# A graph network on one core: lists packed on chip and stored by one DMA, ranks on two engines, gathers reordered

## The chip, the cores and the metric

The kernel runs on one core of one Trainium2 chip. The metric is the device time of one execution in microseconds. Before the change it is 6000.78 us, the median of 3 runs (5998.92 to 6002.14). Lower is better.

## The reference

The input is a graph with 3125 nodes of 64 features and 103125 edges (100000 random ones, both directions, and a loop at each node), sorted by destination. Two networks run one after the other over the same edges, each added to its input and normalized:

```
def _sage_conv(x, src, dst, Wl, Wr, b, n_nodes):          # 3 layers, relu between them
    msgs = x[src]
    summed = segment_sum(msgs, dst, n_nodes)
    cnt = segment_sum(ones, dst, n_nodes)
    agg = summed / maximum(cnt, 1.0)[:, None]
    return agg @ Wl + x @ Wr + b

def _transformer_conv(h, src, dst, ...):                   # 4 layers, 8 heads of 16
    q, k, v = (h@Wq.T+bq)[dst], (h@Wk.T+bk)[src], (h@Wv.T+bv)[src]
    alpha = sum(q * k, axis=-1) / sqrt(16)
    ex = exp(alpha - segment_max(alpha, dst)[dst])
    a = ex / (segment_sum(ex, dst)[dst] + 1e-16)
    out = segment_sum(a * v, dst)
    x_r = h @ Ws.T + bs
    beta = sigmoid(concat([out, x_r, out - x_r]) @ Wbeta.T)
    return beta * x_r + (1 - beta) * out

x = _layernorm(x + L0(x));  x = _layernorm(x + L1(x))      # L1: each layer with layer norm and a 128-512-128 gelu block
```

## The kernel before, in words

The nodes are sorted by their number of edges and cut into T = 25 tiles of 128 positions, one node per partition. The edges of a tile are cut into chunks of CH = 8 slots per node; there are 116 chunks in this input. Where the largest number of edges is at most 64 (it is here), the second of two branches runs, and this text speaks of it alone.

**Preparation.** TensorE makes a histogram of the destinations (L1313). From it each node gets a key (its edges times 4096 and a part that makes it unique), an offset of its run of edges, and a count. VectorE makes the *rank* of each node, the number of larger keys: for each of 25 tiles one instruction compares 3200 keys with the 128 keys of a column and sums (L657 to L661). GpSimd then scatters the records of each tile by rank to `posrec` (L484 to L486), SyncE loads the sorted records back as `posn` (L365), VectorE splits the biases in three bf16 parts in the meantime (L670 to L685), and makes `meta`, the first chunk of each tile (L686 to L711). GpSimd gathers the features of the sorted nodes to `x0` (L491 to L493) and then 64 slots of source numbers for each node to `raw64` (L571 to L573).

**Lists and counts.** `build_counts` on VectorE (L757 to L795) makes of `raw64` the list of sources, `slot_list`, in which empty slots hold the number DUMMY, and the high and low parts of each source, `halves`. TensorE turns these, ScalarE copies them to `halvesT`. Then for 13 pairs of tiles and four quarters each VectorE builds one-hot tiles (L791), TensorE multiplies them (L1354, 32 products a round), ScalarE copies the product to one of two buffers `cq` (L1139), and SyncE stores it to `counts` (L439). In SyncE's program the stores of the list, one for each chunk (L431 to L435), stand ahead of the stores of the counts. The three first layers (L1374) then multiply the counts with the features, which need no gather.

**Layers.** In the four layers of the second network SyncE loads the ids of a chunk (`ids<-slot_ids`, L411) to one of NB = 4 buffers, GpSimd gathers for each slot of 128 nodes a row of 264 floats, keys and values (L524), VectorE makes scores and weighted values (L930 to L955), TensorE sums them (L1461). At the end of every five tiles `gated_parts` (L1001) divides by the sum of the weights.

The order of the work is the order in which each engine's code is written; engines meet by semaphores alone. `wait_count` is a wait and a step of a counter. `drain` waits for the engine's own writes. DMAs from SyncE are issued in its order.

## Time and profile before

| | us |
|---|---|
| median of 3 runs | 6000.78 |
| the profiled execution | 6016.33 |
| its span | 6014.5 |
| PE busy | 3010.6 (50%) |
| DVE busy | 3164.7 (53%) |
| ACT busy | 1210.5 (20%) |
| POOL busy | 3533.4 (59%) |

In the profile PE is TensorE's matmuls, PEld its weight loads, DVE VectorE, ACT ScalarE, POOL GpSimd, SP SyncE; a q behind a name is the engine's sequencer. L660 is line 660 of the kernel. Busy times are those of one execution, taken with the profiler on. PE's busy time says little of how much it achieves, since matmuls are pipelined. The four layers take about the last four fifths of the span; POOL alone issues 3432 gathers there. The chain that ended last names POOL for 29% of the span and "issue", the time between two instructions in which an engine waits for nothing, for 28%.

### The profile page before, as it was taken

The numbers are of one execution on the slowest core, as the hardware profiler recorded it, in microseconds if no ns is written. First come the engines' busy times: TensorE is split into PE (matmuls) and PEld (weight loads), VectorE is DVE, ScalarE is ACT, GpSimd is POOL, SyncE is SP. The second block draws the span as 40 slices with busy tenths as digits, with TensorE's granted clock in tenths as the row PEclk, the third lists the DMA queues.
The fourth block names the chain that finished last, engine by engine and source line by source line (L and its number), as shares of the span: only waits on it lengthen the run. The fifth ranks groups of instructions, "written<-read, shape, count | busy, mean of one in ns | idle before, by whom it ended". The sixth has DMA issues, their size and how long they took to land.

```text
span 6014.5 us, 99269 instructions
## 1 busy us (share of the span) xinstructions
PE 3010.6 (50%) x15853; PEld 2674.8 (44%) x15854; DVE 3164.7 (53%) x5727; ACT 1210.5 (20%) x2554; POOL 3533.4 (59%) x3690
## 2 busy tenths in 40 slices
PE   6015976744445455344554563445545534455554
PEld 6015976523444454343544442444444434444443
DVE  4722533325566566356565653565666445665664
ACT  0002310111122223111222231112222311122222
POOL 0220011057777776677777756777777577777773
PEclk9999998856667666665666776656676756666676
DMA  1001245334443443444434434444344244443441
GB/s 56 3 11 47 74 169 187 113 80 106 108 109 100 108 108 91 88 106 107 109 101 107 108 80 97 106 107 107 103 108 107 75 102 107 108 106 104 107 105 39
DMA packets 286736, 580.17 MB, mean 96 GB/s; under 512 B 148699, under 2 KB 151225, under 8 KB 278630
## 3 DMA queue, kind: packets, MB, share of 16 engines
q0 software_dynamic: 174384, 481.78, 31.4%
q1 hardware_dynamic: 112206, 97.12, 5.4%
q14 instruction: 137, 1.12, 0.1%
q8 instruction: 9, 0.15, 0.0%
HBM read 540.35 MB, written 39.48 MB: 96 GB/s over the span
## 4 chain that ended last, share of the span: by engine, by line
POOL 29%; issue 28%; POOLq 13%; PE 12%; DMA 6%; DVE 6%; DVEq 2%; SPq 2%; ACT 1%; ACTq 1%
POOL pool_a L524 27%; POOLq L308 9%; PE psum L1354 4%; DMA pool_a<-kvtab,ids 3%; DMA ids<-slot_ids 2%; PE psum L1374 2%; PE psum L1313 1%; DVE pool_a L660 1%; POOLq L538 1%; PE psum L1425 1%; POOLq L540 1%; PE psum L1461 1%; POOLq L542 1%; SPq L435 1%; PE psum L1445 1%
## 5 line engine op out<-in xcount | busy, mean ns | idle before, releaser
L524 POOL DMA_INDIRECT pool_a<-kvtab,ids x3432 | 3279.5, 956 | 1163.3 <-issue 1049.1
L1461 PE MATMUL psum<-wv,ident 128*128 x8352 | 1829.5, 405 | 2204.2 <-DVE wv L955 2193.4
L1461 PEld LDWEIGHTS psum<-wv,ident 128*128 128x128 f32 x8352 | 1716.0, 302 | 2353.7 <-issue 2353.3
L930 DVE TENSOR_TENSOR prod<-pool_a,psum 128x1024 f32<-128x1024 f32 x464 | 566.0, 1220 | 1228.4 <-SPq L396 1144.1
L1206 ACT ACT_TABLE_LOAD x384 | 492.7, 1283 | 1902.2 <-DVE delta L940 1813.0
L950 DVE TENSOR_TENSOR wv<-pool_a,psum 128x1088 f32 x464 | 597.3, 1287 | 169.4 <-issue 169.4
L936 DVE TENSOR_REDUCE score<-prod 128x1088 f32 x464 | 597.4, 1288 | 104.1 <-issue 104.1
L554 POOL DMA_INDIRECT xtab<-pool_b,posn x50 | 47.9, 959 | 625.3 <-DVEq L737 619.4
L554 POOL DMA_INDIRECT kvtab<-pool_b,posn x100 | 103.3, 1033 | 340.1 <-ACTq L1174 306.9
L1206 ACT ACTIVATE expo<-delta x464 | 121.9, 263 | 756.8 <-DVE delta L940 752.6
L1445 PE MATMUL psum<-turned_work,w 128*128 128x128 f32 x800 | 153.2, 354 | 174.5 <-ACT turned_work L1162 174.5
L1445 PEld LDWEIGHTS psum<-turned_work,w 128*128 128x128 f32 x800 | 133.4, 253 | 198.2 <-issue 198.2
L1374 PE MATMUL psum<-pool_a,arena 100*128 100x192 bf16 x1920 | 183.3, 251 | 67.1 <-DVEq L807 63.5
L1354 PE MATMUL psum<-arena 128*100 128x64 bf16 x832 | 146.1, 347 | 128.7 <-ACTq L1141 124.6
L1374 PEld LDWEIGHTS psum<-pool_a,arena 100*128 100x128 bf16 x1920 | 175.7, 146 | 68.8 <-issue 68.8
L1354 PEld LDWEIGHTS psum<-arena 128*100 128x100 bf16 x832 | 143.8, 263 | 129.2 <-issue 129.2
L791 DVE TENSOR_TENSOR arena<-pool_a,arena 128x3200 bf16<-128x3200 bf16 (+1 forms) x52 | 77.0, 1521 | 196.4 <-PE psum L1354 187.8
L485 POOL DMA_INDIRECT posrec<-rec,rank_i x25 | 29.2, 1169 | 250.3 <-DVEq L668 242.9
L938 DVE TENSOR_REDUCE score<-score x464 | 106.5, 229 | 119.5 <-issue 119.5
L1425 PE MATMUL psum<-wqkvs,turned_work 128*128 (+1 forms) x250 | 169.1, 764 | 0.0
L1139 ACT CAST pool_b<-psum 100x512 bf16<-100x512 f32 x208 | 106.5, 597 | 307.2 <-PE psum L1354 175.9
L948 DVE COPY psum<-expo 128x64 f32 x464 | 105.6, 228 | 117.8 <-ACTq L1208 67.0
(217 smaller groups left out, 3002.4 us busy)
## 6 DMA issues: line engine op xcount, KB each, us to landing
pool_a<-kvtab,ids POOLq DMA_INDIRECT x3432
arena<-counts SPq DMA_DIRECT2D x60, 800.0 KB
counts<-pool_b SPq DMA_DIRECT2D x52, 400.0 KB
pool_a<-counts SPq DMA_DIRECT2D x15, 800.0 KB
ids<-slot_ids SPq DMA_DIRECT2D x464, 4.0 KB
pool_a<-xtab SPq DMA_DIRECT2D x3, 800.0 KB
slot_ids<-pool_b SPq DMA_DIRECT2D x116, 4.0 KB, 1.4
pool_a<-natural SPq DMA_DIRECT2D x1, 1600.0 KB, 6.3
```

What stands on the lines that cost most here:

```text
L308: first_id = eng.value_load(ids[0:1, u, s:s + 1], min_val=0, max_val=DUMMY)
L524: pool.indirect_dma_start(rows[:, u, s, :], None, table, bass.IndirectOffsetOnAxis(ap=ids[:, u, s:s + 1], axis=0)).then_inc(rows_ld[u], 16)
L554: pool.indirect_dma_start(table, bass.IndirectOffsetOnAxis(ap=posn[:, t, 0:1], axis=0), rows[:, t, :], None).then_inc(stored, 16)
L930: nc.vector.tensor_tensor(prod[:, :, :, 0:DH], kv[:, bass.ds(u, 1), :, 0:HID].rearrange("p u s (h d) -> p (u s) h d", d=DH), q_t.rearrange ...
L936: nc.vector.tensor_reduce(score[:, this, :, 0:CH].rearrange("p a h s -> p s (a h)"), prod[:, :, :, :], AX.X, ALU.add)
L950: nc.vector.tensor_tensor(wv[:, bass.ds(v, 1), 0:CH, :].rearrange("p a s (h w) -> p (a s) h w", w=VW), kv[:, bass.ds(u, 1), :, HID:KV].rea ...
L1206: nc.scalar.activation(expo[:, v, :, :].rearrange("p a h s -> p (a h s)"), delta[:, v, :, :].rearrange("p a h s -> p (a h s)"), ACT.Exp)
L1354: mm = nc.tensor.matmul(psum[4 * (v % 2) + d // DB][0:HI, d % DB * 2 * LO:(d % DB + 1) * 2 * LO], hots[v % 2][0][:, :, d], hots[v % 2][1][ ...
L1374: mm = nc.tensor.matmul(p_big[i][:, 0:3 * D], cnt[i][:, :, b], x3[:, b, :, :].rearrange("a c f -> a (c f)"), start=(b == 0), stop=(b == LO ...
L1425: nc.tensor.matmul(p_wide[bank][:, :], hT[:, i * P:(i + 1) * P], wqkvs[:, bass.ds(layer, 1), :], start=False, stop=True).then_inc(S["proj_ ...
L1445: mm = nc.tensor.matmul(p_wide[bank][:, c * P:(c + 1) * P], w1[:, c * P:(c + 1) * P], h1T[:, i * P:(i + 1) * P], start=True, stop=True)
L1461: mm = nc.tensor.matmul(p_acc[:, 0:HEADS * VW], ident[:, :], wv[:, bass.ds(g % 2, 1), s, :], start=(s == 0), stop=(s == CH))
```

## The change

- **Ranks on two engines.** VectorE makes the ranks of the even tiles, ScalarE those of the odd ones, by the sum of the signs of (key - own key): half of that sum and half of 3199 is the number of larger keys. Each rank is made an integer at once, and GpSimd scatters tile by tile as ranks come, in place of all after the last.
- **Slots first.** GpSimd gathers `raw64` before `x0`. VectorE's copy of `x0` moves behind `build_counts`.
- **The list.** `slot_ids` is laid out by partition, then chunk, in place of chunk, then partition. VectorE packs the list itself: a loop over the 25 tiles writes 64 slots at the place of the tile's first chunk, each tile over the unused end of the one before. One DMA stores it. The loop stands behind the last work on the halves, ahead of the wait for `halvesT`.
- **Nodes without edges.** A factor `has_edges`, 0 or 1, multiplies the reciprocal of the sum of weights in `gated_parts`.

```
+    ACT_RANKS = tuple(t for t in range(T) if t % 2)
-        slot_ids = dram("slot_ids", (GMAX + NB, P, CH), I32)
+        slot_ids = dram("slot_ids", (P, GMAX + NB, CH), I32)
+        less_key = sb("less_key", [P, T])
+        compared = pool_a[:, 2 * NP + 3 * P:2 * NP + 3 * P + NP // 2].bitcast(BF16)
-        SL = (T * SS + (NB - 1) * CH)
+        SL = (T + 1) * SS
...
@@ SyncE: feed (ids of a chunk), lists_and_counts
-                            sp.dma_start(ids[:, u, :], slot_ids[bass.ds(g + u, 1), :, :].rearrange("a p s -> (a p) s")).then_inc(ids_ld[u], 16)
+                            sp.dma_start(ids[:, u, :], slot_ids[:, bass.ds(g + u, 1), :].rearrange("p a s -> p (a s)")).then_inc(ids_ld[u], 16)
...
                 sp.wait_ge(S["lists_ready"], 1)
-                with sp.Fori(0, T) as t:
-                    lo = base(sp, t)
-                    with sp.Fori(lo, base(sp, t + 1)) as g:
-                        at = (t * SS + (g - lo) * CH).with_bounds(min_val=0, max_val=SL - CH)
-                        sp.dma_start(slot_ids[bass.ds(g, 1), :, :].rearrange("a p s -> (a p) s"), slot_list[:, bass.ds(at, CH)]).then_inc(S["lists_st"], 16)
+                sp.dma_start(slot_ids[:, 0:SL // CH, :].rearrange("p g s -> p (g s)"), slot_list).then_inc(S["lists_st"], 16)
...
-                wait_count(sp, S["lists_st"], total * 16)
+                sp.wait_ge(S["lists_st"], 16)
@@ GpSimd
             for t in range(T):
+                if t in ACT_RANKS:
+                    pool.wait_ge(S["rank_act"], ACT_RANKS.index(t) + 1)
+                else:
+                    pool.wait_ge(S["rank_dve"], t + 1 - sum(a < t for a in ACT_RANKS))
                 pool.indirect_dma_start(posrec, bass.IndirectOffsetOnAxis(ap=rank_i[:, t:t + 1], axis=0),
                                         rec[:, t, :], None).then_inc(S["rec_st"], 16)
...
-            for t in range(T):
-                pool.indirect_dma_start(x0[:, t, :], None, xtab,
-                                        bass.IndirectOffsetOnAxis(ap=posn[:, t, 0:1], axis=0)).then_inc(S["xgath"], 16)
             pool.wait_ge(S["meta_ready"], 1)
...
+            def features_in():
+
+                for t in range(T):
+                    pool.indirect_dma_start(x0[:, t, :], None, xtab,
+                                            bass.IndirectOffsetOnAxis(ap=posn[:, t, 0:1], axis=0)).then_inc(S["xgath"], 16)
...
                 for t in range(T):
                     pool.indirect_dma_start(raw64[:, t, :], None, runs,
                                             bass.IndirectOffsetOnAxis(ap=posn[:, t, 1:2], axis=0)).then_inc(S["raw64_ld"], 16)
+                features_in()
@@ VectorE: ranks
-            for t in range(T):
-                if t:
-                    dve.drain()
-                nc.vector.tensor_scalar(greater, keys_bc, nat_col[:, 0, t:t + 1], 0.0, ALU.is_gt, ALU.add,
-                                        accum_out=rank_f[:, t:t + 1])
+            nc.vector.tensor_scalar(less_key[:, :], nat_col[:, 0, :], -1.0, None, ALU.mult)
+            dve.drain().then_inc(S["less_ready"], 1)
...
-            dve.drain()
-            nc.vector.tensor_copy(rank_i[:, :], rank_f[:, :])
             dve.drain().then_inc(S["rec_ready"], 1)
+            for t in range(T):
+                if t not in ACT_RANKS:
+                    nc.vector.tensor_scalar(greater, keys_bc, nat_col[:, 0, t:t + 1], 0.0, ALU.is_gt, ALU.add,
+                                            accum_out=rank_f[:, t:t + 1])
+                    dve.drain()
+                    nc.vector.tensor_copy(rank_i[:, t:t + 1], rank_f[:, t:t + 1])
+                    dve.drain().then_inc(S["rank_dve"], 1)
@@ VectorE: build_counts
-                nc.vector.memset(slot_list[:, T * SS:SL], DUMMY)
+                nc.vector.memset(slot_list, DUMMY)
...
-                nc.vector.tensor_tensor(slot_list[:, 0:T * SS].rearrange("p (t s) -> p t s", s=SS), slot_f, slot_v, ALU.add)
-                dve.drain().then_inc(S["lists_ready"], 1)
...
                 dve.drain().then_inc(S["halves_ready"], 1)
+                with dve.Fori(0, T) as t:
+                    at = (base(dve, t) * CH).with_bounds(min_val=0, max_val=SL - SS)
+                    nc.vector.tensor_tensor(slot_list[:, bass.ds(at, SS)], slot_f[:, bass.ds(t, 1), :].rearrange("p t s -> p (t s)"),
+                                            slot_v[:, bass.ds(t, 1), :].rearrange("p t s -> p (t s)"), ALU.add)
+                    dve.drain()
+                dve.drain().then_inc(S["lists_ready"], 1)
                 dve.wait_ge(S["halvesT_ready"], PAIRS)
@@ VectorE: gated_parts
                 nc.vector.reciprocal(rden[:, :, :], rden[:, :, :])
                 dve.drain()
+                nc.vector.tensor_tensor(rden[:, :, :], rden[:, :, :], has_edges[:, ts].unsqueeze(2).to_broadcast((P, G, HEADS)), ALU.mult)
+                dve.drain()
@@ ScalarE, ahead of all else
+            act.wait_ge(S["nat_ldb"], 16)
+            act.wait_ge(S["less_ready"], 1)
+            for t in ACT_RANKS:
+                nc.scalar.activation(compared, keys_bc, ACT.Sign, bias=less_key[:, t:t + 1], accum_out=rank_f[:, t:t + 1])
+                act.drain()
+                nc.scalar.activation(rank_i[:, t:t + 1], rank_f[:, t:t + 1], ACT.Copy, scale=0.5, bias=0.5 * (NP - 1))
+                act.drain().then_inc(S["rank_act"], 1)
```

VectorE at the ranks, before (pool_a holds the keys, rec the records of the nodes):

```order
L655 COPY nat_col<-psum 128x75 [waits nat_turned,nat_ldb]
L660 TENSOR_SCALAR pool_a,rank_f<-pool_a,nat_col 128x3200 x25
L662 COPY rec<-node_i 128x25
L663 CAST rec<-nat_col 128x25
L664 CAST rec<-nat_col 128x25
L665 COPY rec<-node_i 128x25
L667 CAST rank_i<-rank_f 128x25
L670 MEMSET ones_rows 3x128
```

And now:

```order
L664 COPY nat_col<-psum 128x75 [waits nat_turned,nat_ldb]
L666 TENSOR_SCALAR less_key<-nat_col 128x25
L668 COPY rec<-node_i 128x25
L669 CAST rec<-nat_col 128x25
L670 CAST rec<-nat_col 128x25
L671 COPY rec<-node_i 128x25
L675 TENSOR_SCALAR pool_a,rank_f<-pool_a,nat_col 128x3200
L678 CAST rank_i<-rank_f 128x1
```

The record copies moved ahead of the ranks; each rank is followed by its own copy, 13 pairs in all, and the biases' work (L670 before) follows the last.

VectorE at the end of the work on the halves and before the first one-hot tiles (the two of 128x3200 and 128x2048), before (pool_b holds the list, arena the halves):

```order
L774 TENSOR_SCALAR pool_a<-pool_a 128x1600
L776 CAST arena<-pool_a 128x1600
L777 TENSOR_SCALAR pool_a<-pool_a 128x1600
L779 CAST arena<-pool_a 128x1600
L783 TENSOR_SCALAR arena<-arena 128x13x64
L784 COPY pool_a<-iota 128x3200
L787 UNCONDITIONAL_BRANCH [waits halvesT_ready]
L787 ISA
L791 ISA [waits hot2_used]
```

And now:

```order
L794 COPY pool_a<-iota 128x3200
L796 UNCONDITIONAL_BRANCH
L796 ISA
L292 TENSOR_LOAD meta
L292 ISA x2
L798 ISA x2
L798 TENSOR_TENSOR pool_b<-pool_a 128x64
L796 REGISTER_ALU
L796 COMPARE_AND_BRANCH
L803 UNCONDITIONAL_BRANCH [waits halvesT_ready]
```

Between the last copy and the wait for halvesT_ready there is now a loop with a read of meta, register steps and an add of 64 columns; the program passes it 25 times.

SyncE at the lists, before (cq_ready is ScalarE's word that a buffer of counts is full):

```order
L433 UNCONDITIONAL_BRANCH
L433 ISA
L435 ISA
L435 DMA slot_ids<-pool_b 128x8
L433 REGISTER_ALU
L433 COMPARE_AND_BRANCH
L431 REGISTER_ALU
L431 COMPARE_AND_BRANCH
L436 UNCONDITIONAL_BRANCH
L436 ISA
L439 ISA [waits cq_ready]
L439 DMA counts<-pool_b 100x2x1024
```

And now:

```order
L435 DMA slot_ids<-pool_b 128x1664 [waits lists_ready]
L436 UNCONDITIONAL_BRANCH
L436 ISA
L439 ISA [waits cq_ready]
L439 DMA counts<-pool_b 100x2x1024
```

The loops over tiles (L431) and chunks (L433) went; the first store of counts stands right behind the one store of the list.

## Rows read from the trace of the kernel before

**Rows 1.** Stretches: length, busy (count) of PE, PEld, DVE, ACT, POOL, clock, DMA.

```profile
152.00:244.00 92.00, 0.00 (x0) 0.00 (x0) 89.50 (x56) 0.00 (x0) 0.00 (x0) 1.00 0.00 0
244.00:287.00 43.00, 0.04 (x1) 0.04 (x1) 15.21 (x17) 0.00 (x0) 29.37 (x26) 1.00 0.06 3
...
401.00:525.00 124.00, 0.00 (x0) 0.00 (x0) 2.96 (x2) 1.88 (x4) 0.00 (x0) 1.00 0.08 9
525.00:788.00 263.00, 261.35 (x1536) 261.20 (x1536) 136.17 (x92) 99.72 (x196) 0.00 (x0) 1.00 0.26 76
```

**Rows 2.** Order of time at the ranks: start, length in us, instruction, idle before.

```profile
152.45 3.55 DVE L660 TENSOR_SCALAR_CACHE_REDUCE pool_a<-pool_a,nat_col 128x3200 f32<-128x3200 f32 x1
...
243.93 0.18 DVE L667 CAST rank_i<-rank_f 128x25 int32<-128x25 f32 x1
244.28 0.17 DVE L670 MEMSET ones_rows<- 3x128 bf16 x1 [0.17 <-issue]
244.44 1.13 POOL L485 DMA_INDIRECT posrec<-rec,rank_i  x1 [242.94 <-DVEq L668]
```

**Rows 3.** Order of time, from the bias split to DVE's read of posn.

```profile
259.87 0.41 DVE L679 CAST triw<-wv 1x512 bf16<-1x512 f32 x1
...
280.01 0.96 POOL L485 DMA_INDIRECT posrec<-rec,rank_i  x1 [0.30 <-issue]
...
286.61 0.18 DVE L687 CAST off_pos<-posn 128x25 f32<-128x25 int32 x1 [26.32 <-DMA posn<-posrec]
```

**Rows 4.** Groups by line: two widths of ScalarE's activation.

```profile
L1234 ACT ACTIVATE hs<-h 128x640 f32<-128x640 f32 x5 | 3.7, 736 | 1.6 <-issue 1.6
...
L1206 ACT ACTIVATE expo<-delta x464 | 121.9, 263 | 756.8 <-DVE delta L940 752.6
```

**Rows 5.** Order of time: last step of meta, POOL's two sets of gathers.

```profile
289.29 0.14 DVE L710 TENSOR_SCALAR meta<-meta_i 1x1 int32<-1x1 int32 x1
...
318.08 0.94 POOL L572 DMA_INDIRECT pool_a<-src_run,posn  x1 [0.30 <-issue]
...
348.82 0.94 POOL L572 DMA_INDIRECT pool_a<-src_run,posn  x1 [0.30 <-issue]
351.71 0.99 DVE L760 TENSOR_SCALAR pool_a<-pool_a 128x1600 f32<-128x1600 int32 x1 [31.46 <-DMA pool_a<-src_run,posn]
```

**Rows 6.** Order of time: a memset, then lists, halves and counts.

```profile
0.98 0.73 DVE L594 MEMSET pool_b<- 128x806 int32 x1 [0.86 <-PEq L1561]
...
358.56 1.82 DVE L772 TENSOR_TENSOR pool_b<-pool_a 128x1600 int32<-128x1600 f32 x1
...
362.34 155.53 SPq L435 DMA_DIRECT2D slot_ids<-pool_b  x116
...
367.06 7.60 PE L1346 MATMUL psum<-ident,arena 128*128 128x128 f32 x26 [78.24 <-DVEq L785]
...
375.53 2.96 DVE L791 TENSOR_TENSOR arena<-pool_a,arena 128x3200 bf16<-128x3200 bf16 x2 [8.56 <-ACT arena L1128]
...
378.79 5.66 PE L1354 MATMUL psum<-arena 128*100 128x64 bf16 x32 [4.13 <-DVE arena L791]
...
525.34 5.66 PE L1354 MATMUL psum<-arena 128*100 128x64 bf16 x32 [124.58 <-ACTq L1141]
...
781.07 5.62 PE L1354 MATMUL psum<-pool_a 128*100 128x64 bf16 x32
```

**Rows 7.** Order of time in a layer: DVE's product behind reads of meta.

```profile
1611.39 1.22 DVE L930 TENSOR_TENSOR prod<-pool_a,psum 128x1024 f32<-128x1024 f32 x1 [1.09 <-issue]
```

**Rows 8.** One line's instructions: count, least, median, most in ns.

```profile
L1006 DVE TENSOR_SCALAR rden<-acc x20: 183/194/249, 1605.5 to 5925.7; 128x40 f32<-128x40 f32 x20
```
```profile
L933 DVE TENSOR_SCALAR prod<-ids x464: 212/330/473, 1263.8 to 5914.0; 128x64 f32 x155
```

**Rows 9.** POOL's waits in the layers: in total, times, longest in us.

```profile
POOL pool_a L524 <- issue: 1044.2, 3382, 3.7
POOL pool_a L524 <- DMA ids<-slot_ids: 114.2, 44, 10.0
```

More of the change, by code:

```diff
@@ L107, in build @@
         inv_cnt = sb("inv_cnt", [P, T])
+        has_edges = sb("has_edges", [P, T])
         chunks_f = sb("chunks_f", [32, 4])
@@ L269, in build @@
         names = """const_pool const_dve dst_free dst_ld src_ld zero_st hot_ready hot_used hist_done pre_ready pre_done
-            nat_ready nat_st nat_ld nat_ldb nat_turned rec_ready rec_st pos_ld deg_ready degT_done cnt_ready base_done
+            nat_ready nat_st nat_ld nat_ldb nat_turned rec_ready less_ready rank_dve rank_act rec_st pos_ld deg_ready degT_done cnt_ready base_done
             meta_ready run_ready raw_in ids_ready ids_stored xgath x_ready x_st w_ld catp catt catc mm_done out_ready
@@ L422, in lists_by_chunk @@
                         wait_count(sp, S["ids_ready"], g + (u + 1))
-                        sp.dma_start(slot_ids[bass.ds(g + u, 1), :, :].rearrange("a p s -> (a p) s"), ids_out[:, u, :]).then_inc(ids_st[u], 16)
+                        sp.dma_start(slot_ids[:, bass.ds(g + u, 1), :].rearrange("p a s -> p (a s)"), ids_out[:, u, :]).then_inc(ids_st[u], 16)
                     for u in range(NB):
@@ L573, in _ @@
                                             bass.IndirectOffsetOnAxis(ap=posn[:, t, 1:2], axis=0)).then_inc(S["raw64_ld"], 16)
+                features_in()
                 with pool.Fori(0, LS - 1) as layer:
@@ L690, in _ @@
             nc.vector.tensor_scalar(inv_cnt[:, :], deg_pos[:, :], 1.0, None, ALU.max)
+            nc.vector.tensor_scalar(has_edges[:, :], deg_pos[:, :], 1.0, None, ALU.min)
             dve.drain()
@@ L862, in _, with features @@
             dve.drain()
-            dve.wait_ge(S["xgath"], 16 * T)
-            nc.vector.tensor_copy(xp.rearrange("p t d -> p (t d)"), x0[:, :, :].rearrange("p t d -> p (t d)"))
+            def features():
+                dve.wait_ge(S["xgath"], 16 * T)
+                nc.vector.tensor_copy(xp.rearrange("p t d -> p (t d)"), x0[:, :, :].rearrange("p t d -> p (t d)"))
+                dve.drain()
             total = chunk_total(dve)
-            dve.drain()
             with dve.If(base(dve, 1) > SC):
+                features()
                 mask_by_chunk()
@@ L873, in _ @@
                 build_counts()
+                features()
                 sage_by_counts()
@@ L1010, in gated_parts @@
                 dve.drain()
+                nc.vector.tensor_tensor(rden[:, :, :], rden[:, :, :], has_edges[:, ts].unsqueeze(2).to_broadcast((P, G, HEADS)), ALU.mult)
+                dve.drain()
                 for i in range(G):
```

## Prediction

> **What bounds the kernel now.** I read the table of stretches first, then the order of time of the first 800 us, then the chain of waits and POOL's waits in the rest. The program has two parts. From about 1250 us to the end it is four layers of gathers, which the change touches only through two small edits. Before that lie the preparation and the three summing layers, and there the stretches show engines that idle in turn: from 152 to 244 us only DVE works (89.5 of 92 us), from 244 to 287 us POOL scatters (29.4 of 43), and from 401 to 525 us no compute engine does more than 3 us of work in 124 [rows 1]. So the preparation is one chain: ranks on DVE, scatters on POOL, two sets of gathers on POOL, the list stores on SP, the counts on PE. An edit to any link of it moves the end one for one, as long as nothing else comes late.
>
> **Ranks and scatters.** Before, 25 rank instructions of 3.55 us run from 152.45 us; with the drain between them one starts every 3.65 us ((243.93 - 152.45) / 25). rank_i is written at 243.93 and the first scatter is issued at 244.44 [rows 2]. The 25 scatters take until 280.01, and their landing and the load of posn bring DVE's copy of it to 286.61 [rows 3]. Now DVE makes 13 ranks, ACT 12. A DVE rank gets a copy of one column and a drain more: the copy of 25 columns and its drain took 243.93 to 244.28, 0.35 us, a smaller one less; I take 0.25 us, so 3.9 us for each. With the key's negation and the four record copies moved ahead (0.18 us each, largely overlapped, about 0.6 us with their drains) DVE starts at 153.1 and ends at 153.1 + 13 x 3.9 = 203.8 us. ACT: no row shows a 3200 wide activation. Two rows give the slope: 736 ns at 640 columns and 263 ns at 72 make 0.83 ns a column, so 2.9 us at 3200 [rows 4]; with reading the sum, a small copy and drains about 3.5, and 12 x 3.5 + 1.3 for the table load = 43 us, done by 196. Bounds: it decides only above 4.1 us each; at DVE's own price of 3.55 plus 0.5 it still doesn't. POOL needs 1.25 us for a scatter, a pair of ranks takes 3.9, so only one scatter is left after the last rank. It is issued at 204.2 instead of 280.01, and posn is there at 204.2 + (286.61 - 280.01) = 210.8.
>
> What is late next: the bias split. It stands behind the ranks on DVE, and took from 244.28 to the last cast at 259.87 + 0.41, 16 us, hidden beside the scatters [rows 3]. Now its cover is gone: DVE reads posn at 203.8 + 16.2 = 220.0. So this step brings 286.6 - 220.0 = 66.6 us, not the 76 that the scatters alone would.
>
> The rank instruction passes 3200 columns in 3.55 us, 1.11 ns each, while the plain copy and tensor_scalar of 1600 columns pass one in 0.62 ns [rows 5]: the rank form doesn't run at the double pace. The Trainium skill (SBUF — State Buffer, Who interferes with whom) says that tensor_scalar in a two port mode shuts GpSimd out of writing descriptors, but not the form that writes out its accumulator; by that, scatters run freely beside ranks. If they were shut out, only one would pass between two ranks; that is a rival below.
>
> **Slots gathered first.** The chain from DVE's copy of posn to meta took 2.9 us (286.61 to the last step at 289.29 + 0.14, with its drain) [rows 3, 5]. Before, POOL issued the 25 feature gathers meanwhile and after, from 286.84 to 318.08, and only then the slot gathers. Now POOL waits for meta (222.9), reads three values (about 0.5 us each with their branches, about 2.4 in all) and issues the first slot gather at 225.3. The 25 took 318.08 to 348.82; at 0.94 us and 0.30 of issue each, 24 x 1.25 = 30. Then 2.9 us to DVE's first instruction on them: 351.71 before, 225.3 + 30 + 2.9 = 258.2 now, 93.5 us earlier [rows 5]. The feature gathers follow from 256.5 to about 288 and are needed only at DVE's copy behind the counts: hidden.
>
> **Preparing the counts.** From 351.71 to the first transpose at 367.06 it is 15.35 us. The list add (1.82 + 0.1) goes out, the memset of the list grows from 24 to 1664 columns (0.73 us for 806, so 1.4): 14.85, and 0.3 for meeting POOL's gathers. The transposes start at 273.4, the halves are ready 8.5 us later as before (367.06 to 375.53) [rows 6].
>
> Now the DVE loop over 25 tiles stands before the first one-hot build. No row shows it. The nearest: in the layers, between a memset and the next product, DVE reads one value of meta and does a few register steps: 1.09 us of idle [rows 7]. An iteration has that, an add of 64 columns (0.23 us; another form of that size took 0.21 at least [rows 8]), a drain, and a counting step with a branch: I take 1.65 us, 41 us in all. Bounds: 1.0 us if register work runs ahead of the engine (25 us), and 1.65 plus a full POOL gather of 0.95 each time (65 us) if adds wait for POOL's port. The transposes cover 8.5 of it, the rest is new on the path: the first one-hot build goes to 273.4 + 41.2 + 0.2 = 314.8 (before 375.53).
>
> **One store for the lists.** 116 stores from SP took 155.5 us from 362.34. SP's counts stores stand behind them in its program; ACT has two buffers for counts, so after four rounds everything waited: PE from 401 to 525.34, 124.6 us [rows 1, 6]. Now one store of 852 KB is issued at about 315 and can be moving until 325, when the first counts store is due. That one has room: a round of PE is 5.44 us, ACT has to wait for a store of two rounds before. The stall is gone, and I see nothing that takes its place: in the 48 rounds from 525 to 788 PE was busy 261.35 of 263 us while DVE had 136 and ACT 100.
>
> PE starts at 314.8 + 3.26 = 318.1 and needs 52 rounds: the pace is (781.07 - 525.34)/47 = 5.441, so 51 x 5.441 + 5.62 = 283.1, and ends at 601.2. Before it ended at 781.07 + 5.62 = 786.7. **The sum so far is 185.5 us.** It is 124.6 (stall) + 60.7 (first build 375.5 to 314.8), to the rounding. What follows up to 1250 us is unchanged and comes 185.5 us earlier.
>
> **Layers.** The multiplication by has_edges is 128x40 with a drain, 20 times; the like takes 0.19 us [rows 8], so 0.25 each: at most 5 us, nothing at least, since DVE has pauses between chunks. POOL pauses 1044.2 us in 3382 times for nothing but issue, and waits for ids only 44 times, 114.2 us [rows 9]. The ids rows now lie 414,336 bytes apart instead of 32; number and size of the pieces (128 of 32 bytes) stay. With four buffers a load is issued long before POOL needs it; I take 0 and keep 0 to 44 x 0.3 = 13 us. Together +3.
>
> The profiled execution took 6016.33 us with a span of 6014.5, the median of the runs is 6000.78. Span after: 6014.5 - 185.5 + 3 = 5832; the median moves by the same 182.5: **5818 us**, 3.0% less.
>
> **Rivals.** (1) *Gathers in the way of DVE.* The feature gathers now run beside DVE's preparation and its list loop. For it: beside POOL's gathers the same small DVE instruction took 212 to 473 ns [rows 8]. Against: that is 0.26 us, and 25 times 0.26 is 7. Only if every add waits for a whole gather, 24 us: 5842. (2) *The loop is cheap.* If its register reads run ahead, 1.0 us an iteration, 16 us less: 5802. (3) *Ranks shut out the scatters.* One passes per DVE rank, 12 are left over at 203.8, 12 x 1.25 = 15 us, posn at 226 instead of 220: 5824. The rank form's pace of 1.11 ns a column, against 0.62 of the plain forms, speaks against it. (The Trainium skill, SBUF — State Buffer, Who interferes with whom, gives this blocking for the forms at double pace.) (4) *The layers give some back*: zeroing, ids and chance each at their upper ends, 5 + 13 + a few: 5840. (5) *Slower than before.* Each ids load touches 128 far places in memory. If that delayed each of 464 chunks by 1 us with nothing to hide it, 464 us would be added: 6001 - 185 + 464 = 6280. It decides from 185/464 = 0.4 us for every chunk. For it: all 464 loads have the new layout. Against: POOL's gathers fetch random rows already and a wait was seen only 44 times. That the change doesn't do what it says would show in the stall staying at 124 us; the order of SP excludes it.
>
> **How the numbers follow.** Forecast 0.72, rival 1 0.09, rival 2 0.07, rival 3 0.04, rival 4 0.05, rival 5 0.03. The forecast's own range is 5803 to 5833. The loop's bounds and the layers widen it to 5795 to 5850; outside lie rival 5 and the ends of the others. A measurement of this kernel tells some 0.2% (12 us) from none. All cases but the fifth save over 150 us, so faster 0.97; the fifth gives 0.01 to no change and 0.02 to slower.
>
> **What would show it.** In the profile after: the last DVE rank near 204 us; DVE's read of posn about 16 us behind it, not behind the posn load; the first slot gather near 225; DVE at its loop from about 273 to 314 while PE and ACT are idle behind it (if it ends before 300, rival 2; after 330, rival 1); one store of the list; no gap in PE over some us between 318 and 601; the layers as long as before within 20 us. The prediction is wrong if PE still pauses in the counts (then a store is late, not its issue), or if POOL's waits for ids grow well over 114 us.

## The result, and the profile after

The changed kernel took 5823.48 us, median of 4 runs (5816.06 to 5830.34); the kernel before, run beside it, 6001.25 us (5998.92 to 6002.14). The ratio is 0.9704, with a 95% interval of 0.9687 to 0.9721: 3.0% faster. The forecast was 5818 us, in a range of 5795 to 5850. The profiled execution took 5830.34 us with a span of 5828.5; before, the span was 6014.5.

First the preparation in order of time (start, length in us, engine and line, instruction, and in brackets the idle time before it with what ended it). Lines are those of the changed kernel.

```profile
152.67 3.55 DVE L675 TENSOR_SCALAR_CACHE_REDUCE pool_a<-pool_a,nat_col 128x3200 f32<-128x3200 f32 x1 [0.16 <-issue]
152.94 2.96 ACT L1136 ACTIVATE pool_a<-pool_a,less_key 128x3200 bf16<-128x3200 f32 x1
...
156.37 2.96 ACT L1136 ACTIVATE pool_a<-pool_a,less_key 128x3200 bf16<-128x3200 f32 x1
156.59 3.55 DVE L675 TENSOR_SCALAR_CACHE_REDUCE pool_a<-pool_a,nat_col 128x3200 f32<-128x3200 f32 x1
...
194.07 0.20 ACT L1138 ACTIVATE rank_i<-rank_f 128x1 int32<-128x1 f32 x1 [0.38 <-issue]
...
203.40 0.15 DVE L678 CAST rank_i<-rank_f 128x1 int32<-128x1 f32 x1
...
203.86 0.96 POOL L489 DMA_INDIRECT posrec<-rec,rank_i  x1 [1.71 <-DVEq L679]
...
206.18 0.39 SPq L369 DMA_DIRECT2D posn<-posrec  x1
...
219.32 0.41 DVE L690 CAST triw<-wv 1x512 bf16<-1x512 f32 x1
...
219.90 0.18 DVE L698 CAST off_pos<-posn 128x25 f32<-128x25 int32 x1 [0.17 <-issue]
...
222.66 0.14 DVE L722 TENSOR_SCALAR meta<-meta_i 1x1 int32<-1x1 int32 x1
228.90 0.98 POOL L580 DMA_INDIRECT pool_a<-src_run,posn  x1 [24.07 <-issue]
...
258.89 0.94 POOL L580 DMA_INDIRECT pool_a<-src_run,posn  x1 [0.30 <-issue]
...
261.84 0.99 DVE L772 TENSOR_SCALAR pool_a<-pool_a 128x1600 f32<-128x1600 int32 x1 [39.04 <-DMA pool_a<-src_run,posn]
...
277.34 7.61 PE L1376 MATMUL psum<-ident,arena 128*128 128x128 f32 x26 [55.17 <-DVEq L795]
...
278.46 0.23 DVE L798 TENSOR_TENSOR pool_b<-pool_a  x1 [1.21 <-issue]
...
314.94 0.23 DVE L798 TENSOR_TENSOR pool_b<-pool_a  x1 [1.29 <-issue]
315.43 0.38 SPq L435 DMA_DIRECT2D slot_ids<-pool_b  x1
315.89 2.96 DVE L807 TENSOR_TENSOR arena<-pool_a,arena 128x3200 bf16<-128x3200 bf16 x2 [0.73 <-issue]
...
319.15 5.66 PE L1384 MATMUL psum<-arena 128*100 128x64 bf16 x32 [34.20 <-DVE arena L807]
...
596.63 5.62 PE L1384 MATMUL psum<-pool_a 128*100 128x64 bf16 x32
```

These rows stand beside [rows 2, 3, 5, 6]. Two engines now make ranks at once, one every 3.92 us on DVE and one every 3.43 on ACT. DVE's read of posn carries only 0.17 us of idle time, where it had waited 26.32 us for the load [rows 3]: posn is back early and DVE itself is late, with the last cast of the bias split just ahead. And ahead of the first counting matmul stand 34.20 us in which PE waits for DVE: the loop at L798.

Then the stretches (length; busy time and count of PE, PEld, DVE, ACT, POOL; clock; DMA), to be held against [rows 1]:

```profile
152.00:204.00 52.00, 0.00 (x0) 0.00 (x0) 48.80 (x44) 40.02 (x37) 23.29 (x25) 1.00 0.02 1
204.00:262.00 58.00, 0.77 (x5) 0.28 (x5) 16.73 (x28) 0.00 (x0) 26.00 (x28) 1.00 0.11 17
262.00:318.00 56.00, 7.39 (x26) 3.93 (x26) 21.93 (x41) 4.84 (x13) 28.39 (x24) 1.00 0.10 28
318.00:603.00 285.00, 283.10 (x1664) 282.96 (x1664) 152.71 (x104) 105.10 (x206) 0.00 (x0) 1.00 0.26 74
```

From 318 to 603 us PE is busy for 283.10 of 285 us: the empty stretch of 124 us is gone, and nothing stands in its place. POOL's waits in the layers (in total, times, longest), answering to [rows 9]:

```profile
POOL pool_a L531 <- issue: 1049.1, 3385, 3.6
POOL pool_a L531 <- DMA ids<-slot_ids: 96.2, 47, 5.6
```

[Rows 9] leave out the first gathers of the layers. Over the whole span the kernel before paused 1049.1 us for issue as well, in 3388 times.

The last round of counts, at 596.63, ends at 596.63 + 5.62 = 602.3 us; before it ended at 786.7. That is 184.4 us of the 186.0 us by which the two spans differ, so 1.6 us remain for all that follows.

### The profile page after: what moved, and what is told of

It reads as the page before. It is cut to its first block, busy times and chain, and to the rows that moved or that the text cites. A ratio compares the mean times of both kernels' runs of the same rounds, so it can differ in the third digit from the quotient of the medians.

```text
span 5828.5 us, 98656 instructions
## 1 busy us (share of the span) xinstructions
PE 3000.8 (51%) x15853; PEld 2664.8 (46%) x15854; DVE 3127.7 (54%) x5761; ACT 1250.5 (21%) x2590; POOL 3534.5 (61%) x3690
## 4 chain that ended last, share of the span: by engine, by line
POOL 28%; issue 27%; PE 13%; POOLq 13%; DMA 7%; DVE 6%; DVEq 4%; ACT 2%; ACTq 1%; SPq 0%
POOL pool_a L531 27%; POOLq L312 9%; PE psum L1384 5%; DMA pool_a<-kvtab,ids 3%; DMA ids<-slot_ids 2%; PE psum L1404 2%; PE psum L1343 2%; POOLq L545 1%; PE psum L1455 1%; POOLq L547 1%; PE psum L1491 1%; POOLq L549 1%; DVE score L957 1%; DVE pool_a L675 1%; DVEq L956 1%
## 5 line engine op out<-in xcount | busy, mean ns | idle before, releaser
L531 POOL DMA_INDIRECT pool_a<-kvtab,ids x3432 | 3282.1, 956 | 1145.2 <-issue 1049.1
L1491 PE MATMUL psum<-wv,ident 128*128 x8352 | 1807.1, 402 | 2207.8 <-DVE wv L976 2203.9
L1491 PEld LDWEIGHTS psum<-wv,ident 128*128 128x128 f32 x8352 | 1695.6, 299 | 2356.7 <-issue 2356.3
L1384 PE MATMUL psum<-arena 128*100 128x64 bf16 x832 | 146.1, 347 | 34.2 <-DVE arena L807 34.2
L1243 ACT COPY acc<-psum 128x136 f32<-128x136 f32 x100 | 27.3, 273 | 620.3 <-PE psum L1491 620.3
L961 DVE TENSOR_TENSOR delta<-score x464 | 108.5, 234 | 76.7 <-issue 36.6
```

The costliest lines, as they stand in the source:

```text
L531: pool.indirect_dma_start(rows[:, u, s, :], None, table, bass.IndirectOffsetOnAxis(ap=ids[:, u, s:s + 1], axis=0)).then_inc(rows_ld[u], 16)
L1384: mm = nc.tensor.matmul(psum[4 * (v % 2) + d // DB][0:HI, d % DB * 2 * LO:(d % DB + 1) * 2 * LO], hots[v % 2][0][:, :, d], hots[v % 2][1][ ...
L1491: mm = nc.tensor.matmul(p_acc[:, 0:HEADS * VW], ident[:, :], wv[:, bass.ds(g % 2, 1), s, :], start=(s == 0), stop=(s == CH))
```

## The experiments

Each edit is made to the changed kernel unless it says otherwise. A step is judged by where it stands in the trace. The total is a weaker witness: the same code gave profiled spans of 5828.5 and 5807.1 us, and both had the first counting matmul at 319.1. So where it matters a total is held against both measurements of the changed kernel, 5823.48 us and its repeat, 5827.98 us.

**The changed kernel again (a0_after_again)**

> The changed kernel once more, for its own spread: the first four runs of it lay between 5816 and 5830 us, those of before between 5999 and 6002. If the layers' new ids layout makes its time vary, these runs spread over more than 10 us again; if those four were chance, they spread over 5 us. Median 5815 to 5832 by either.

Measured: 5827.98 us (5808.92 to 5833.32), with the kernel before at 6013.25 beside it, ratio 0.9694 [0.9679, 0.9709]. The gain repeats, and the changed kernel does spread over more than 10 us, but so did the kernel before here (6002.23 to 6024.68), so the spread doesn't speak for the new layout. In the trace the ranks come 0.4 us later, GpSimd's pause before the first slot gather is 3.21 instead of 3.56 us, and from that gather to the counts all stands in the same places to 0.1 us. The 21 us between the two spans lie behind the counts. What moves them is open.

**The list stores back on SP (e1_sp_loop)**

```diff
-                sp.dma_start(slot_ids[:, 0:SL // CH, :].rearrange("p g s -> p (g s)"), slot_list).then_inc(S["lists_st"], 16)
+                with sp.Fori(0, T) as t:
+                    lo = base(sp, t)
+                    with sp.Fori(lo, base(sp, t + 1)) as g:
+                        at = (t * SS + (g - lo) * CH).with_bounds(min_val=0, max_val=SL - CH)
+                        sp.dma_start(slot_ids[:, bass.ds(g, 1), :].rearrange("p a s -> p (a s)"), slot_list[:, bass.ds(at, CH)]).then_inc(S["lists_st"], 16)
...
+                nc.vector.tensor_tensor(slot_list[:, 0:T * SS].rearrange("p (t s) -> p t s", s=SS), slot_f, slot_v, ALU.add)
...
-                with dve.Fori(0, T) as t:
```

> One part undone: the list is made by one add again and stored by 116 DMAs from SP in a loop, in the new layout; all else as changed. My theory: SP's loop blocks the counts stores again. First list store at about 272.5 us, PE's resumption 163 us behind it as before the change (362.34 to 525.34), at 435.5, 48 rounds of 5.44 follow, so the counts end 94 us later than in the changed kernel: 5918 us. Rival (the stall had another cause, the memory that counts are written to): no gap in PE, and without the DVE loop about 30 us less than the changed kernel, 5793.

Measured: 5923.02 us, ratio 0.985 [0.9831, 0.9869]; 99.5 us over the changed kernel, 95.0 over its repeat. SP and PE in order of time:

```profile
272.98 155.65 SPq L439 DMA_DIRECT2D slot_ids<-pool_b  x116
...
289.95 5.66 PE L1384 MATMUL psum<-arena 128*100 128x64 bf16 x32 [4.12 <-DVE arena L807]
...
436.25 3.96 PE L1384 MATMUL psum<-arena 128*100 128x64 bf16 x22 [124.32 <-ACTq L1171]
```

Both sides of the exchange are seen: without DVE's loop the counts start 29.2 us earlier, and the stall of 124.3 us is back. 124.3 - 29.2 = 95.1 us, and the counts end 95.3 us later (697.6 against 602.3), where 94 had been expected. So the packed list is worth about 95 us net.

**All ranks on DVE (e2_ranks_dve)**

```diff
-    ACT_RANKS = tuple(t for t in range(T) if t % 2)
+    ACT_RANKS = ()
```

> One part undone: all 25 ranks on DVE, still scattered tile by tile; all else as changed. Theory: the ranks are the path and a rank with its copy takes 3.92 us, so the last is at 152.7 + 98.1 = 250.8 instead of 203.7: 47 us more, 5871 us. Rival (POOL's scatters or the split hide a part): under 35 us more.

Measured: 5872.93 us, ratio 0.9768 [0.9751, 0.9786], 49 us over the changed kernel and 45 over its repeat. The first counting matmul comes at 366.80 us instead of 319.15, 47.65 later:

```profile
366.80 5.66 PE L1377 MATMUL psum<-arena 128*100 128x64 bf16 x32 [34.21 <-DVE arena L807]
```

**Features gathered first (e3_features_first)**

```diff
+            for t in range(T):
+                pool.indirect_dma_start(x0[:, t, :], None, xtab,
+                                        bass.IndirectOffsetOnAxis(ap=posn[:, t, 0:1], axis=0)).then_inc(S["xgath"], 16)
             pool.wait_ge(S["meta_ready"], 1)
...
-                features_in()
```

> One part undone: the 25 feature gathers ahead of the slot gathers again; all else as changed. Theory: the feature gathers now start when posn has landed, at about 210.6, while DVE still splits biases, so 10 to 12 us of their 31 are hidden and the wait and code fetch before the first slot gather (222.8 to 228.9) too; the first slot gather comes at 241.9 instead of 228.9, and DVE's preparation saves 1 us since POOL is quiet beside it: 12 us more, 5835. Rival (the order is worth all its 25 gathers): 31 us more, 5854.

Measured: 5846.95 us, ratio 0.9725 [0.9707, 0.9742], 23 us over the changed kernel and 19 over its repeat. POOL in order of time:

```profile
210.60 0.97 POOL L496 DMA_INDIRECT x<-xtab,posn  x1 [5.59 <-DMA posn<-posrec]
211.88 1.94 POOL L496 DMA_INDIRECT x<-xtab,posn  x1 [0.30 <-issue]
...
245.74 0.95 POOL L576 DMA_INDIRECT pool_a<-src_run,posn  x1 [0.31 <-issue]
```

The slot gathers start 16.8 us later than in the changed kernel (245.74 against 228.90), and counting starts 16.7 us later. So the order of the two sets is worth 16.7 us, not the 31 that the feature gathers take: they could begin at 210.60, beside the bias split, and used the 18 us for which POOL otherwise waits. It lies between the two expectations, nearer the lower one of 12 us. That one counted the early start, but with gathers at their undisturbed pace: four of them took 1.60 to 2.46 us, 3.8 us more in all.

**Only the layout of slot_ids, in the kernel before (e4_layout_only)**

```diff
-        slot_ids = dram("slot_ids", (GMAX + NB, P, CH), I32)
+        slot_ids = dram("slot_ids", (P, GMAX + NB, CH), I32)
...
-                            sp.dma_start(ids[:, u, :], slot_ids[bass.ds(g + u, 1), :, :].rearrange("a p s -> (a p) s")).then_inc(ids_ld[u], 16)
+                            sp.dma_start(ids[:, u, :], slot_ids[:, bass.ds(g + u, 1), :].rearrange("p a s -> p (a s)")).then_inc(ids_ld[u], 16)
```

> The kernel before with the new layout of slot_ids alone (the SP loop stores each chunk's rows 414,336 bytes apart, the layers load them so). Theory: the layout costs nothing in the layers; the ratio to before is 0.998 to 1.003. Rival (loads of 128 far rows are slower and POOL waits for ids): at 0.4 us for each of 464 loads 186 us more, ratio 1.03, and POOL's waits for ids grow over 200 us from 114.

Measured: 6003.29 us against 6005.8 of the kernel before, ratio 0.9996 [0.9986, 1.0006]. The rival that could have made the kernel slower is refuted; POOL's waits for ids were 114.2 us with the old layout [rows 9], and with the new one:

```profile
POOL pool_a L524 <- DMA ids<-slot_ids: 98.3, 52, 5.8
```

**Without the zeroing (e5_no_zeroing)**. This kernel leaves out the multiplication by has_edges.

```diff
-                nc.vector.tensor_tensor(rden[:, :, :], rden[:, :, :], has_edges[:, ts].unsqueeze(2).to_broadcast((P, G, HEADS)), ALU.mult)
-                dve.drain()
```

> The changed kernel without the multiplication by has_edges in the layers; it leaves out the zeroing of nodes without edges. Theory: it costs 0 to 5 us, so 5818 to 5828 beside 5823 to 5828 of the changed kernel; by time alone it may not be told from nothing, since the layers of one kernel differ by some 8 us a layer between runs. Rival (it is on the path at all 20 places with its drain and a delay of POOL behind it, over 0.5 us each): more than 10 us less.

Measured: 5818.0 us (5812.63 to 5832.55), ratio 0.9684 [0.9667, 0.9701]. Its interval overlaps with the changed kernel's. The time is 5.5 us below the first runs of the changed kernel and 10.0 below the repeat, so "more than 10 us" isn't supported, and nothing closer can be told from the totals. In the changed kernel's trace the multiplication is 20 instructions of 0.20 us, 4.1 us of DVE in all without the drains. The zeroing costs little or nothing; its size on the path can't be told.

**List additions inside the counting loop (e6_list_in_counts)**

```diff
-                with dve.Fori(0, T) as t:
...
                     for v in range(4):
+                        if v == 0:
+                            with dve.If(k > 0):
+                                list_tile((2 * k - 1).with_bounds(min_val=0, max_val=T - 1))
+                        if v == 1:
+                            list_tile((2 * k).with_bounds(min_val=0, max_val=T - 1))
                         wait_count(dve, S["hot2_used"], 4 * k + (v + 1))
```

The store of the list moves behind SP's stores of the counts, and the second one-hot tile to the place of raw64.

> The changed kernel with the list loop taken off the path: one or two tiles of the list are made in each pass of the counts loop, where DVE waits for PE, the second one-hot tile moves to the place of raw64, and the one store of the list goes out behind the counts. Theory: the first one-hot build follows the transposes at about 286 instead of 315.9 and PE keeps its 5.44 us a round: 30 us less, 5795. Rival (a list tile of 1.5 us does not fit in DVE's pause of 2.5 us a round and slows PE's rounds): under 20 us less, and PE's counts take over 290 us.

Measured: 5791.19 us (5787.94 to 5799.27), ratio 0.9646 [0.9625, 0.9667]. DVE and PE in order of time:

```profile
289.22 5.66 PE L1395 MATMUL psum<-arena 128*100 128x64 bf16 x32 [4.42 <-DVE arena L816]
290.02 0.23 DVE L776 TENSOR_TENSOR pool_b<-pool_a  x1 [1.09 <-issue]
...
566.70 5.62 PE L1395 MATMUL psum<-pool_a 128*100 128x64 bf16 x32
```

Counting starts 29.9 us earlier and still takes 283 us (289.22 to 572.32): the additions sit in DVE's pauses there.

**The bias split behind meta (e7_split_late)**

```diff
-            nc.vector.memset(ones_rows[:, :], 1.0)
...
             dve.wait_ge(S["pos_ld"], 16)
...
+            nc.vector.memset(ones_rows[:, :], 1.0)
```

> The changed kernel with the bias split moved behind meta, beside the slot gathers. Theory A: the split is the last thing before posn is read, so the first slot gather comes 9.7 us earlier (posn read at 210.3 instead of 219.9) and the end with it: 5816. Theory B: the same, but the split's casts and memsets keep POOL from issuing, as beside the first feature gathers of the run with features first, where four gathers took 1.6 to 2.5 us instead of 0.95: the slot gathers take 4 us longer, 5 to 6 us remain: 5820.

Measured: 5815.95 us (5809.34 to 5823.07), ratio 0.9684 [0.9662, 0.9705]. That is theory A's number, but from the total alone the theories can't be told apart. From the trace they can, in order of time:

```profile
210.19 0.18 DVE L682 CAST off_pos<-posn 128x25 f32<-128x25 int32 x1 [6.61 <-DMA posn<-posrec]
...
218.89 1.53 POOL L580 DMA_INDIRECT pool_a<-src_run,posn  x1 [14.06 <-issue]
...
219.97 2.35 DVE L722 TENSOR_TENSOR turned_work<-turned_work,bias_rows 1x2112 f32<-1x2112 f32 x1
220.73 2.43 POOL L580 DMA_INDIRECT pool_a<-src_run,posn  x1 [0.30 <-issue]
...
223.00 1.25 DVE L718 CAST tri<-turned_work 1x2112 bf16<-1x2112 f32 x1
223.46 1.61 POOL L580 DMA_INDIRECT pool_a<-src_run,posn  x1 [0.30 <-issue]
...
256.62 0.99 DVE L773 TENSOR_SCALAR pool_a<-pool_a 128x1600 f32<-128x1600 int32 x1 [27.36 <-DMA pool_a<-src_run,posn]
```

DVE now reads posn as soon as it is loaded and the first slot gather goes out 10.0 us earlier, but the check of the slots comes only 5.2 us earlier (256.62 against 261.84). Five gathers beside the split took 1.53 to 2.45 us instead of 0.94. That is theory B: half of the gain is lost to contention, though theory B also blamed the memsets, and the three large ones end before the first gather. Each slow gather ends 0.81 to 0.86 us after the DVE instruction that was running when it began: 223.16 behind 222.32, 225.07 behind 224.25. DVE itself keeps its pace (2.35 and 1.25 us, as in the changed kernel).

**GpSimd's branch turned round (e9_pool_branch)**

```diff
-            with pool.If(base(pool, 1) > SC):
+            with pool.If((SC + 1) - base(pool, 1) > 0):
```

The bodies of the two paths change places.

> The changed kernel with the condition of GpSimd's branch turned round, so that the gathers of the path which is taken stand right behind the branch and not behind the code of the other path. In the changed kernel GpSimd waits for nothing that the profile shows from 225.34 to 228.90 us before its first slot gather. Theory A (the pause is the engine fetching its instructions behind a far jump): the first slot gather goes out at about 225.4 us, the check of the slots on VectorE starts at 258.3 instead of 261.84 us, and the time falls by 3.5 us to about 5820 us. Theory B (the pause is the start of the gather itself, a first use of this kind of transfer with these tables): the first gather stays at 228.9 us and the time at 5823 us. The trace decides, since 3.5 us is below what the times of a few runs tell apart.

Measured: 5816.58 us (5815.35 to 5829.7), ratio 0.9693 [0.9678, 0.9708]. That is 6.9 us under the changed kernel and 11.4 under its repeat, too little to be told from their spread; the trace decides. The chain of waits of the changed kernel, and behind it that of this one:

```profile
225.34 3.56 issue
228.90 0.98 POOL pool_a L580
```

```profile
225.69 0.74 issue
226.44 0.97 POOL pool_a L572
```

The pause shrinks from 3.56 to 0.74 us. From meta's last step to the check of the slots it is 259.35 - 222.88 = 36.47 us, against 39.18. The repeat has 38.76 us there. So the jump costs 2.3 to 2.7 us on the chain. Theory B is refuted, and theory A's 3.5 us was about 1 us too high; that the engine fetches instructions in the pause is argued, not shown.

**The list, the ranks and the hidden split (e8_all_three)**, on the kernel with the list in the counts. SyncE's two loads of the split biases move behind the counts as well:

```diff
-    ACT_RANKS = tuple(t for t in range(T) if t % 2)
+    ACT_RANKS = tuple(t for t in range(T) if t % 2 or t == T - 1)
...
                 features()
+                split_biases()
                 sage_by_counts()
```

> The changed kernel with three further edits: the 25th rank goes to ScalarE (12 on VectorE, 13 on ScalarE), the split of the biases runs on VectorE behind the counts, where it has to wait for the features anyway, and the additions of the slot list run one tile at a time inside the counting loop with the store of the list behind the counts. Theory A (each edit gives what the traces have shown, and they add up): the last rank ends about 2.7 us earlier (the 13th on ScalarE at 200.7 us against 203.4), the read of the positions no longer waits for the split (9.7 us in the run with the split late) and the gathers stay at 0.94 us since nothing of VectorE runs beside them, so that the check of the slots starts at 261.84 - 12.4 = 249.4 us; the list gives 32 us as measured before; together 5823.5 - 12.4 - 32.3 = 5779 us. Theory B (the moved split and the moved additions get in each other's way or in that of the first layer, whose features wait for the split): 10 to 16 us of it come back, 5789 to 5795 us, no faster than the run with the list alone.

Measured: 5780.41 us (5778.15 to 5783.19), ratio 0.9634 [0.9621, 0.9647]. In order of time:

```profile
201.90 0.96 POOL L493 DMA_INDIRECT posrec<-rec,rank_i  x1 [1.71 <-DVEq L683]
203.16 0.96 POOL L493 DMA_INDIRECT posrec<-rec,rank_i  x1 [0.30 <-issue]
204.43 0.95 POOL L493 DMA_INDIRECT posrec<-rec,rank_i  x1 [0.30 <-issue]
...
252.45 0.99 DVE L786 TENSOR_SCALAR pool_a<-pool_a 128x1600 f32<-128x1600 int32 x1 [38.88 <-DMA pool_a<-src_run,posn]
```

The gathers keep their 0.94 us, and the split gives nothing back where it now stands: it ends at 572.8 us, and the next cast waits for a load until 576.47. The check of the slots comes 9.4 us earlier than in the changed kernel instead of 12.4. The ranks began 1.97 us later in this execution (154.64 against 152.67), and moving a rank gave 1.4 us rather than 2.7: behind DVE's last rank there are now three scatters to issue, where there had been one. POOL's 1.26 us a scatter sets the end. Theory B is refuted by the total. Theory A's 5779 us was met to 1.4 us, but with this step 3.0 us late, so in part by luck.

**All four (e10_all_four)**. The three edits of the last run, with GpSimd's branch turned round as well.

> The kernel with the three edits and GpSimd's branch turned round as well. Theory A (far jump costs 3.5 us): the check of the slots starts at 245.9 us and the time is 5775 us. Theory B (the pause is not the jump): as with the three edits alone, 249.4 us and 5779 us.

Measured: 5777.02 us (5772.35 to 5781.52), ratio 0.9628 [0.9615, 0.9641], the fastest version; 46 us under the changed kernel and 51 under its repeat. Its interval overlaps with that of the three edits. What separates them is in the chain:

```profile
214.95 0.74 issue
...
248.62 0.99 DVE pool_a L786
```

The short pause is here too. The check of the slots stands at 248.62, 3.8 us ahead of the run with three edits, of which 1.3 are the earlier start of the ranks (153.30 against 154.64); the rest, 2.5, is the jump. Theory A had the check at 245.9 and B at 249.4, and 248.62 lies nearer B; but both started from a run with three edits at 249.4, which in fact stood at 252.45. Held against that, the step is theory A's in kind and 1 us smaller.

## Why the prediction was right, step by step

| step | forecast | measured |
|---|---|---|
| a DVE rank | 3.9 us | 3.92 |
| an ACT rank | 3.5 us, done by 196 | 3.43, done at 194.3 |
| DVE reads posn, behind the bias split | 220.0 | 219.90 |
| first slot gather | 225.3 | 228.90 |
| check of the slots | 258.2 | 261.84 |
| first transpose | 273.4 | 277.34 |
| DVE's loop, one iteration | 1.65 us | 1.52 |
| first one-hot build | 314.8 | 315.89 |
| counting, start and end | 318.1, 601.2 | 319.15, 602.3 |
| gain up to there | 185.5 us | 184.4 |
| all that follows | +3 us | -1.6 |
| span | 5832 us | 5828.5 |

**The ranks.** The slope from two narrower activations [rows 4] gave 2.9 us for 3200 columns; it took 2.96, with 0.19 for reading the sum and 0.20 for the copy. The point that mattered was not the rank but what stood behind it: the split of the biases had stood beside the scatters, and was taken as the next link. The 0.17 us of idle before DVE's read of posn shows it. The run with the split late shows that it is the cause: the 6.61 us of waiting for the load come back, and the read stands 9.7 us earlier. One thing the prediction passed over: the split had not been free before either. Five scatters beside it took 1.61 to 2.45 us in place of 0.96, which made the scatters 5.1 us longer (the rows stand in the last section).

**The slots first.** Here two sizes were off. After POOL's register reads, which were priced about right, it stands still for 3.56 us in front of its first slot gather, behind a jump past the code of the other path; 2.3 to 2.7 us of this went when the jump did. The sum had no term for this pause. It is the 3.6 us by which all from 228.90 on is late. In the kernel before the step itself didn't show it: there the first slot gather stood behind 25 feature gathers, with 0.30 us of idle time, and so it does in the run with the features first (0.31). A pause of that size did stand elsewhere: the longest of [rows 9] is 3.7 us, and ahead of the first gather of each of the four layers GpSimd paused for 3.39 to 3.71 us with nothing to wait for. Whether these have the same cause wasn't tested. The preparation of the counts took 15.5 us instead of 15.2. The order itself was right. Of its worth the prediction says nothing by itself; measured alone in the changed kernel it is 16.7 us.

**The loop and the store.** The loop was taken at 1.65 us an iteration, between bounds of 1.0 us and 1.65 us plus a gather; it came out at (314.94 - 278.46)/24 = 1.52 us. That gave 2.8 us back, and so the two errors nearly cancel: 1.1 us are left at the start of the counts. That the loop was on the path, and that its additions are hidden inside the counts at no cost, is shown by the 29.9 us that the run with the additions there gained. The stall was the issue of 116 stores, as its return by 124.32 us shows.

**The rivals.** Gathers in DVE's way (1): DVE wasn't slowed by them in the loop, where an addition took 0.22 to 0.27 us and an iteration 1.5, beside gathers and without; the contention is real but runs the other way, gathers waiting for DVE, and was off the path here. The cheap loop (2) needed 1.0 us an iteration. Ranks shutting out scatters (3): all scatters beside ranks took 0.95 to 0.96 us but the first (1.13), and one was left at the end. Layers giving back (4) and the far layout (5): -1.6 us and 0.9996. The forecast for all behind the counts can't be said to be right to 5 us, as the same kernel gave 21 us of difference there.

**The median** fell by 177.8 us where the spans differ by 186.0; the forecast of 182.5 lies between, and all three are within the spread of runs. Beside the repeat it fell by 185.3 us. So the steps up to the end of the counts are confirmed one by one, to 1.1 us in sum and 4 us at most in one of them; that the total came within 6 us of the forecast is in part luck, since the rest of the same kernel moves by 21 us.

## What to carry to other kernels

Where engines work one behind the other, price each link by its own row, and then ask what used to be hidden behind the link that shrinks: here a split of biases of 16 us took the place of 25 scatters. A pause can come up in the same way: the jump of GpSimd cost nothing behind 25 gathers and 2.3 to 2.7 us once the engine had nothing else under way. Work that has to be added should go where its engine pauses anyway: the same 25 additions cost 30 us ahead of the counts and nothing inside them. When work is moved into a pause, look at what runs beside it on the other engine: the split beside the slot gathers took back half of what moving it had gained, and nothing once it stood where GpSimd was idle.

## What the runs showed of the hardware

**GpSimd's scatters and gathers wait for DVE, by the kind of instruction.** Beside the 3.55 us rank instruction (which writes out its accumulator) a scatter took 0.96 us. Beside a cast of 2112 columns on one partition a gather took 1.61 us, and beside a subtraction with both inputs in SBUF 2.43. That this goes by DVE's instruction, and not by scatter or gather, is shown by the kernel before, where scatters ran beside the same split:

```profile
247.13 0.96 POOL L485 DMA_INDIRECT posrec<-rec,rank_i  x1 [0.30 <-issue]
...
251.00 2.35 DVE L683 TENSOR_TENSOR turned_work<-turned_work,bias_rows 1x2112 f32<-1x2112 f32 x1
...
251.73 2.45 POOL L485 DMA_INDIRECT posrec<-rec,rank_i  x1 [0.30 <-issue]
```

The first of them began beside a memset and kept its pace; the five beside casts and subtractions took 1.61 to 2.45 us. The Trainium skill (SBUF — State Buffer, Who interferes with whom) gives DVE and GpSimd a shared port pair with an exclusive lock, which a cast can take in its two-port form and the form that writes out its accumulator can't. The traces agree: 1.61 us beside the cast, which passes a column in 0.59 ns (1.25 us for 2112), and 0.96 beside the rank, at 1.11 ns. Of an instruction with two inputs in SBUF the page says that it contends with GpSimd's reads only, and infers that issuing descriptors isn't hurt. The 2.43 us show that an indirect gather as a whole is held up; it also reads its offsets from SBUF, and no run here separates the two.

**A jump costs GpSimd 2.3 to 2.7 us more than going straight on, when nothing hides it.** The pause before the first slot gather was 3.21 to 3.65 us behind the jump (3.56 in the changed kernel, 3.21 in its repeat, 3.27 and 3.38 with the late and the hidden split, 3.65 with all ranks on DVE) and 0.74 without it, in both runs that had the branch turned round. The Trainium skill (Advanced Engine Details and Errata, ISA Cache) says that an engine holds its instructions in only two large lines. That would fit a refill; no run here shows which line was missing, and none varies the length of the jump.

**The pace of the counting matmuls doesn't depend on the granted clock.** The same stretch as above, of the kernel without zeroing (clock 0.50, the level of 1.2 GHz):

```profile
318.00:603.00 285.00, 283.10 (x1664) 282.96 (x1664) 153.10 (x105) 104.71 (x205) 0.00 (x0) 0.50 0.26 74
```

The changed kernel had 1.00 (2.4 GHz) there, and 283.10 us of busy time as well. Since the ends of matmuls are modelled, starts are the better witness: from the first matmul of the counts to the start of the last round it is 277.5 us at either level (319.15 to 596.63 at 1.00; 335.86 to 613.33, 289.22 to 566.70 and 316.65 to 594.13 at 0.50, in the runs with the features first, the list in the counts and the branch turned round). Ahead of the transposes PE had been idle for 55.1 us without zeroing and 55.2 in the changed kernel, and behind them for 34.7 and 34.2, so the idle time doesn't explain which level was granted. What does is open.
